# Two biases folded into weights and the skip half of a gate moved to the edge stage, in a graph layer on one Trainium2 core

## The edit

- The bias of Q goes into its weights: the transposed normalised tile gets 1 added (on ScalarE in the high part, on VectorE in the low part), and the weights get (bias less their column sum) / 256 added. As normalised rows sum to zero, the product is the same. The feed-forward bias is folded in the same way, and the second normalisation now subtracts its mean explicitly: VectorE computes minus mean times scale (`mb`), and ScalarE adds it.
- The gate's part that depends on x_r becomes a column of the skip weights. The edge stage's matmul has 386 columns (one is padding), and the table row has 129 numbers. In combine the gate's reduction runs over 129 numbers: 128 messages and the column.
- The setup prepares the folded weights.

```diff
--- before.py
+++ after.py
...
+GW = C + 1
...
                 nc.vector.tensor_reduce(ffn_mean[:], ffn_nat[:], AX_X, ALU.add).then_inc(ffn_centred, 1)
                 dve.wait_ge(ffn_centred, 1)
-                nc.vector.tensor_scalar(ffn_less[:], ffn_mean[:], -1.0 / D, None, ALU.mult).then_inc(ffn_centred, 1)
+
+                nc.vector.scalar_tensor_tensor(out=ffn_sum[:], in0=ffn_mean[:], scalar=-1.0, in1=ffn_b[:],
+                                               op0=ALU.mult, op1=ALU.add).then_inc(ffn_centred, 1)
                 dve.wait_ge(ffn_centred, 2)
+                nc.vector.tensor_scalar(ffn_less[:], ffn_sum[:], 1.0 / D, None, ALU.mult).then_inc(ffn_centred, 1)
+                dve.wait_ge(ffn_centred, 3)
...
-                nc.vector.tensor_scalar(b_rows[:, 0, :], b_rows[:, 0, :], 1.0, None, ALU.add).then_inc(parts, 1)
+                nc.vector.tensor_scalar(b_q[:], b_q[:], 1.0, None, ALU.add).then_inc(parts, 1)
                 dve.wait_ge(parts, 1)
-
+                dve.wait_ge(q_summed, 1)
+
+                nc.vector.scalar_tensor_tensor(out=q_mid[:], in0=psG[:, 0:D], scalar=-1.0, in1=b_q[:],
+                                               op0=ALU.mult, op1=ALU.add).then_inc(q_folded, 1)
+                dve.wait_ge(q_folded, 1)
+                for c in range(DC):
+                    nc.vector.scalar_tensor_tensor(out=mixq_b[:, c, :], in0=q_mid[:], scalar=1.0 / D,
+                                                   in1=mixq[:, c, :], op0=ALU.mult, op1=ALU.add).then_inc(q_folded, 1)
+                dve.wait_ge(q_folded, 1 + DC)
...
+                nc.vector.memset(fused_s[:, :, GW:], 0.0)
+                nc.vector.tensor_copy(fused_s[:, :, 1:GW], fused).then_inc(gates, 1)
+                nc.vector.tensor_tensor(skip_gate[:], wbeta[:, 1, :], wbeta[:, 2, :], ALU.subtract).then_inc(gates, 1)
+                nc.vector.tensor_copy(K.b_skip[:, 1:GW], K.b_kvqs[:, 3 * C:4 * C]).then_inc(gates, 1)
+                nc.vector.tensor_tensor(K.gate_w[:, 0:C], wbeta[:, 0, :], wbeta[:, 2, :], ALU.add)
+                nc.vector.memset(K.gate_w[:, C:GW], 1.0)
+                dve.wait_ge(gates, 3)
+                for c in range(DC):
+                    nc.vector.tensor_tensor(gate_prod[:, c, :], fused_s[:, c, 1:GW], skip_gate[:], ALU.mult
+                                            ).then_inc(gates, 1)
+                nc.vector.tensor_tensor(gate_prod[:, DC, :], K.b_skip[:, 1:GW], skip_gate[:], ALU.mult).then_inc(gates, 1)
+                dve.wait_ge(gates, 4 + DC)
+                nc.vector.tensor_reduce(gate_sum[:], gate_prod[:], AX_X, ALU.add).then_inc(gates, 1)
+                dve.wait_ge(gates, 5 + DC)
+                nc.vector.tensor_copy(K.b_skip[:, 0:1], gate_sum[:, DC:DC + 1])
+                nc.vector.tensor_copy(fused_s[:, :, 0], gate_sum[:, 0:DC]).then_inc(gates, 1)
+                dve.wait_ge(gates, 6 + DC)
+
+                nc.vector.tensor_copy(K.mixks.high[:, :, D:], fused_s[:]).then_inc(split, 1)
                 dve.wait_ge(split, 11)
-                nc.vector.tensor_tensor(K.mixks.low[:, :, D:D + C], fused, K.mixks.high[:, :, D:D + C], ALU.subtract
+                nc.vector.tensor_tensor(K.mixks.low[:, :, D:], fused_s[:], K.mixks.high[:, :, D:], ALU.subtract
                                         ).then_inc(split, 1)
-
-                nc.vector.tensor_tensor(K.gate_w[:, 0, :], wbeta[:, 0, :], wbeta[:, 2, :], ALU.add)
-                nc.vector.tensor_tensor(K.gate_w[:, 1, :], wbeta[:, 1, :], wbeta[:, 2, :], ALU.subtract)
...
+                pe.wait_ge(ones_set, 2)
+                pe.wait_ge(cols_copied, 3)
+                for c in range(DC):
+                    mm = nc.tensor.matmul(psG[:, 0:D], all_ones[:], mixq[:, c, :], start=(c == 0), stop=(c == DC - 1))
+                mm.then_inc(q_summed, 1)
+                pe.wait_ge(ffn_centred, 3 + DC)
...
@@ -832,8 +881,8 @@
                     if g == 0:
                         st.wait_dma_free(dve, skip_out)
                     nc.vector.tensor_tensor(
-                        skip[st.s][:, 2 * g:2 * g + 2, :], psK[:, :, D:D + C],
-                        K.b_kvqs[:, 3 * C:4 * C].rearrange("p (a d) -> p a d", a=1).to_broadcast([P, 2, C]),
+                        skip[st.s][:, 2 * g:2 * g + 2, :], psK[:, :, D:D + GW],
+                        K.b_skip[:].rearrange("p (a d) -> p a d", a=1).to_broadcast([P, 2, GW]),
                         ALU.add).then_inc(skip_added, 1)
                     nc.vector.tensor_tensor(
                         z1[st.s][:, 2 * g:2 * g + 2, :], psK[:, :, 0:D],
@@ -944,7 +993,7 @@
                             for n in range(2):
                                 for c in range(DC):
                                     rows = (slice(None), c, slice((2 * g + n) * P, (2 * g + n + 1) * P))
-                                    mm = split_matmul(nc, psK[:, n, 0:D + C], xnT[mid.s], K.mixks, rows, (slice(None), c),
+                                    mm = split_matmul(nc, psK[:, n, 0:D + GW + 1], xnT[mid.s], K.mixks, rows, (slice(None), c),
                                                       start=(c == 0), stop=(c == DC - 1))
                             mm.then_inc(k_done, 1)
                         if g == 0 and st.ahead(1).valid():
...
-        ax = [t.sb(f"cb_ax{s}", [P, HT, 2, C]) for s in range(8)]
+        ax = [t.sb(f"cb_ax{s}", [P, HT, C + GW]) for s in range(8)]
...
-                    sp.dma_start(ax[slot][:, :, 1, :], half_rows(K.skip_tab, st)).then_inc(skip_in[slot], 16)
+                    sp.dma_start(ax[slot][:, :, C:], half_rows(K.skip_tab, st)).then_inc(skip_in[slot], 16)
...
@@ -1461,12 +1511,12 @@
                         dif_of.wait_dma(pool, skip_in)
                         dif_of.wait_dma(pool, agg_in, HT)
                         dif_of.wait_free(pool, S["o"])
-                        nc.gpsimd.tensor_tensor(dif[dif_of.s][:], ax[dif_of.slot(8)][:, :, 1, :],
-                                                ax[dif_of.slot(8)][:, :, 0, :], ALU.subtract).then_inc(S["dif"], 1)
+                        nc.gpsimd.tensor_tensor(dif[dif_of.s][:], ax[dif_of.slot(8)][:, :, GW:],
+                                                ax[dif_of.slot(8)][:, :, 0:C], ALU.subtract).then_inc(S["dif"], 1)
                     if a.valid():
                         a.wait(pool, S["db"], HT)
                         a.wait_free(pool, S["O"])
-                        nc.gpsimd.tensor_tensor(o[a.s][:], dif[a.s][:], ax[a.slot(8)][:, :, 0, :], ALU.add
+                        nc.gpsimd.tensor_tensor(o[a.s][:], dif[a.s][:], ax[a.slot(8)][:, :, 0:C], ALU.add
                                                 ).then_inc(S["o"], 1)
                 sweep(pool, 2 * NU, 8, 5, body, cycle=8, apart=K.pool_waits)
 
@@ -1482,8 +1532,7 @@
                         st.wait_dma(dve, agg_in, HT)
                         st.wait_free(dve, S["ge"])
                     nc.vector.tensor_tensor_reduce(
-                        out=gp[st.s][:, n, :], in0=ax[st.slot(8)][:, n, :, :].rearrange("p a c -> p (a c)"),
-                        in1=K.gate_w[:].rearrange("p a c -> p (a c)"), scale=1.0, scalar=0.0,
+                        out=gp[st.s][:, n, :], in0=ax[st.slot(8)][:, n, 0:GW], in1=K.gate_w[:], scale=1.0, scalar=0.0,
                         op0=ALU.mult, op1=ALU.add, accum_out=gs[st.s][:, n:n + 1]).then_inc(S["gs"], 1)
 
                 def body(st):
@@ -1508,8 +1557,9 @@
                     if st.valid():
                         st.wait(dve, S["Th"])
                         st.wait_free(dve, S["q"])
-                        nc.vector.tensor_tensor(xnT[st.s].low[:], psT[:], xnT[st.s].high[:], ALU.subtract
-                                                ).then_inc(S["Tl"], 1)
+                        nc.vector.scalar_tensor_tensor(out=xnT[st.s].low[:], in0=psT[:], scalar=1.0,
+                                                       in1=xnT[st.s].high[:], op0=ALU.add, op1=ALU.subtract
+                                                       ).then_inc(S["Tl"], 1)
                     if d.valid():
                         d.wait(dve, S["x1"])
                         for n in range(HT):
@@ -1550,8 +1600,15 @@
                     if m.valid():
                         m.wait(dve, S["Mh"])
                         m.wait_free(dve, S["Y"])
-                        nc.vector.tensor_tensor(xmT[m.s].low[:], psM[:], xmT[m.s].high[:], ALU.subtract
-                                                ).then_inc(S["Ml"], 1)
+                        nc.vector.scalar_tensor_tensor(out=xmT[m.s].low[:], in0=psM[:], scalar=1.0,
+                                                       in1=xmT[m.s].high[:], op0=ALU.add, op1=ALU.subtract
+                                                       ).then_inc(S["Ml"], 1)
+                    if d.valid():
+                        d.wait(dve, S["rs"])
+                        d.wait_free(dve, S["xm"], HT)
```

(96 more changed lines are left out.)

## The computation

```python
xn = layernorm(x)                                  # x: (50000, 256)
# graph attention, 4 heads of 32
m = xn @ W_n2m.T                                   # (50000, 128)
q, k, v = m @ Wq.T + bq, m @ Wk.T + bk, m @ Wv.T + bv
e = (edge_attr @ W_edge.T) @ We.T
alpha = segment_softmax(sum_head(q[dst] * (k[src] + e)) * scale, dst)
out = segment_sum((v[src] + e) * alpha, dst)
x_r = m @ Wskip.T + bskip
beta = sigmoid(concat([out, x_r, out - x_r]) @ Wbeta.T)
gnn = (beta * x_r + (1 - beta) * out) @ W_m2n.T
# linear attention, 8 heads of 32
Q, K, V = phi(xn @ wq + bq), phi(xn @ wk + bk), xn @ wv + bv    # phi = elu + 1
mix = (Q @ (K.T @ V) / (Q @ sum(K) + 1e-6)) @ wo + bo
x = x + gnn + mix
x = x + layernorm(x) @ W_ffn.T + b_ffn
```

## Baseline

| | |
|---|---|
| median of 3 runs | 3509.99 us (3507.61 to 3518.74) |
| profiled execution | 3497.06 us, span 3495.2 us |
| busy over the span | PE 88%, PEld 79%, DVE 85%, ACT 55%, POOL 68% |
| granted TensorE clock, mean | 0.971 |

### Profiler output for the unedited kernel

The page is one execution under the profiler, slowest core; times in us unless marked ns, Lnnn a source line. Parts: engine busy times, 40 slices in busy tenths (PEclk is TensorE's granted clock), DMA queues, the critical chain, the costliest instruction groups (busy, mean ns, idle before and its releaser), DMA issues. The chain is left out here.

```text
span 3495.2 us, 82573 instructions
## 1 busy us (share of the span) xinstructions
PE 3062.2 (88%) x20325; PEld 2765.3 (79%) x20349; DVE 2960.9 (85%) x8073; ACT 1931.1 (55%) x4227; POOL 2382.7 (68%) x2687
## 2 busy tenths in 40 slices
PE   3777888799999999999246659999999999999999
PEld 2555666698888888888224449999999999999998
DVE  4666788688888888888777769999999999999998
ACT  2555666333323333223035558777777777777776
POOL 3767788677777777777123337777777777777775
PEclk9999999999999999999668989999999999999999
DMA  3999999765656665655149953333333333333432
GB/s 107 200 195 205 225 240 235 208 198 189 193 189 194 191 195 190 191 187 175 34 123 184 213 150 104 111 112 111 108 108 108 111 113 109 108 108 110 111 110 75
DMA packets 317926, 535.66 MB, mean 153 GB/s; under 512 B 72724, under 2 KB 141868, under 8 KB 317680
## 3 DMA queue, kind: packets, MB, share of 16 engines
q1 hardware_dynamic: 261428, 432.03, 44.9%
q0 software_dynamic: 56448, 103.06, 12.1%
HBM read 326.85 MB, written 208.03 MB: 153 GB/s over the span
## 5 line engine op out<-in xcount | busy, mean ns | idle before, releaser
L791 POOL DMA_INDIRECT at_kv<-kv_tab,at_idx x392 | 399.7, 1020 | 120.2 <-issue 119.2
L1437 POOL DMA_INDIRECT cb_ax<-run_tab,cb_last_edge x392 | 386.0, 985 | 132.1 <-issue 109.2
L797 POOL DMA_INDIRECT at_qd<-q_tab,at_idx x392 | 374.2, 955 | 119.6 <-issue 114.4
L998 ACT ACTIVATE at_ex<-at_z,minus_one 128x512 f32<-128x512 f32 x196 | 142.0, 724 | 428.3 <-DVE at_z L838 428.3
L960 PE MATMUL at_acc<-at_xn,at_phi 128*128 128x257 f32 x1568 | 372.2, 380 | 0.0
L225 POOL DMA_INDIRECT pos_tab<-pj_pos x294 | 300.0, 1020 | 79.9 <-issue 68.3
L179 PE MATMUL at_psK<-mixks_high,at_xnT_low 128*128 128x384 f32 x784 | 297.1, 379 | 41.4 <-DVE at_z L838 41.3
L960 PEld LDWEIGHTS at_acc<-at_xn,at_phi 128*128 128x128 f32 x1568 | 288.5, 190 | 32.5
L592 DVE TENSOR_TENSOR pj_pr<-pj_psP,b_kvqs 128x512 f32<-128x512 f32 (+1 forms) x392 | 191.1, 550 | 116.3 <-DMA q_tab<-pj_pr 115.3
L671 ACT ACTIVATE pj_xn<-pj_x,pj_mr 128x256 f32<-128x256 f32 x392 | 214.3, 596 | 114.4 <-DVE pj_mr L600 114.2
L180 PE MATMUL at_psK<-mixks_low,at_xnT_high 128*128 128x384 f32 x784 | 264.9, 338 | 0.0
(11 more groups left out here) (275 smaller groups left out, 11262.4 us busy)
## 6 DMA issues: line engine op xcount, KB each, us to landing
pj_x<-in_x_dram SPq DMA_DIRECT2D x98, 512.0 KB, 7.2
kv_tab<-pj_pr SPq DMA_DIRECT2D x98, 512.0 KB
at_x<-in_x_dram SPq DMA_DIRECT2D x98, 512.0 KB
cb_x<-in_x_dram SPq DMA_DIRECT2D x196, 256.0 KB, 3.2
out_dram<-cb_y SPq DMA_DIRECT2D x196, 256.0 KB
q_tab<-pj_pr SPq DMA_DIRECT2D x98, 256.0 KB
vj_tab<-at_vj SPq DMA_DIRECT2D x98, 256.0 KB, 2.2
skip_tab<-at_skip SPq DMA_DIRECT2D x98, 256.0 KB
```

The lines of the kernel that those rows point to most:

```text
L791: nc.gpsimd.indirect_dma_start(out=kv[st.slot(6)][:, n, :], out_offset=None, in_=K.kv_tab[:, :], in_offset=bass.IndirectOffsetOnAxis(ap=id ...
L797: nc.gpsimd.indirect_dma_start(out=qd[st.slot(6)][:, n, :], out_offset=None, in_=K.q_tab[:, :], in_offset=bass.IndirectOffsetOnAxis(ap=idx ...
L1437: nc.gpsimd.indirect_dma_start(out=ax[st.slot(8)][:, n, 0, :], out_offset=None, in_=K.run_tab[:, :], in_offset=bass.IndirectOffsetOnAxis(a ...
```

## A guess before measuring

It took combine to be bound by TensorE and VectorE, with VectorE becoming the limit: 0.16 us over 196 half units, 31 us, less 3 for edge stage and setup, gives 28 us. Forecast 3481 us, 3460 to 3502 in 8 of 10 cases.

## Measured

Slower: a run takes 3.5% more time than it did.

The kernel became slower: 3633.3 us (3625.61 to 3639.88) against 3508.8 us (3501.73 to 3518.74), ratio 1.0352, 95% interval 1.0318 to 1.0386. That is 124.5 us more where 28 us less was forecast.

A forecast was written before the change was run, and what follows sets the result against it.

The forecast's parts named there:

- Combine is bounded by TensorE and close behind by VectorE: Combine stage, 2100 to 3400 us: TensorE 1299 us busy of 1300, VectorE 1280, so both are near their limit.
- TensorE falls to about 6.7 us a half unit: Combine, TensorE: two of three 512-column bias matmuls per half unit go, about 0.23 us each, leaving about 6.7 us.
- A gate reduction takes 290 ns on 129 numbers: Combine, VectorE: each of two gate reductions shrinks from 256 to 129 elements, 416 to 290 ns, saving 0.25 us in all.
- The new small operation costs 0.16 us: Combine, VectorE: the mean term adds one tiny operation of 0.16 us, leaving a net saving of 0.09 us.
- VectorE has 6.98 us of work left: Combine, per half unit: VectorE becomes the limit with 6.98 us of work; with a little waiting, 7.02 us instead of 7.18.
- ScalarE pays 0.4 us and stays off the limit: Combine, ScalarE: bias operands in two normalising activations and two high-part copies raise about 5.7 us a half unit to 6.1.
- Edge stage 2 us, setup 0 to 2 us: Edge stage: two more columns in 24 matmuls a unit cost 2 us over 98 units; setup costs 0 to 2 us.
- The slower way: Combine: longer ScalarE operations hold back the high-part copy VectorE awaits, 0.25 us per half unit, near 3524 us; slower: 0.06.
- The wait that the prediction had feared: Combine: VectorE waits for ScalarE's next high-part copy, held back by longer ScalarE operations; a stall of 0.25 us per half unit.

## Afterwards

### Why the prediction was wrong

The main cause: the small new VectorE operation (minus mean times scale, two numbers per partition) takes 1.13 us instead of 0.16, since it streams two inputs from SBUF and GpSimd's 1.26 us low-part subtraction, which starts just before it in every half unit, keeps it out until its end. With this operation alone left out (ScalarE adding a constant in its place), the kernel took 3420.6 us instead of 3633.3: 213 us over 196 half units, 1.09 us each. In the trace it holds VectorE up for 1.06 us on average, from its start to the next operation's (as from 3005.53 to 3006.61). The rest of the change was worth 81 us, from 3501.9 us for the kernel before, as measured beside it, to 3420.6.

That GpSimd is what holds it: with GpSimd's subtraction cut to four numbers and VectorE's program untouched, the kernel took 3509.1 us, and the operation 0.15 us where it started ahead of GpSimd's next operation and 0.65 us, to that one's end, where it started behind. That its two streamed inputs are what lets it be held: written as two operations, with the scale as a per-partition scalar, it ran at 0.32 us for both in the middle of the subtraction. Each of the two also works on one number instead of two, which was not tried by itself.

Point by point:

- *Combine is bounded by TensorE and close behind by VectorE.* Right. The kernel before had TensorE busy for 1299 us of 1300 and VectorE for 1280; with the operation left out both are busy for 1196 us or more of 1200.
- *TensorE falls to about 6.7 us a half unit.* Right: without the operation the half unit takes 6.69 us, and TensorE is busy all of it.
- *A gate reduction takes 290 ns on 129 numbers.* Right: 274 ns, from 416.
- *The new small operation costs 0.16 us.* This is the step that failed: it cost 1.06 to 1.09. The figure came from a row of the same size, but of another form: one streamed input, and no large GpSimd operation beside it. Nothing was asked about what GpSimd does at that moment, though the operation waits for GpSimd's power, and GpSimd's next instruction is the subtraction. The order of the program fixed the collision. Where it is not held, the operation adds only 0.06 us from start to start, so the time would have been some 12 us above 3420.6 (an estimate): about 69 us gained, not 28.
- *VectorE has 6.98 us of work left.* Too much, even without the hold: it came out at about 6.75 (6.69 and 0.06). A row gives the duration of a record, and records of VectorE overlap, so the small operation's 0.16 was 0.10 too dear; and of the 7.18 us before, about 0.19 was waiting (an estimate), not 0.11: the step behind the residual addition took 0.79 us on average where it takes 0.60 without a wait.
- *ScalarE pays 0.4 us and stays off the limit.* Right in size: the activation with a bias operand took 593 ns where the copy with a scale took 496, the high-part copy 670 ns where it had been 588, and its busy time over the span rose from 1931 to 2005 us, 0.37 us a half unit.
- *Edge stage 2 us, setup 0 to 2 us.* Not contradicted, but not shown: combine began 2.7 us later, and with the same stages ahead of it, it began anywhere from 2093.4 to 2115.5 us in the executions of the other variants measured beside them.
- *The slower way: the operation delays ScalarE by its place between GpSimd's power and the activation, 3524 us.* The place was right and the mechanism wrong. When ScalarE did not wait for the result, the kernel still took 3625.9 us. VectorE's own time is lost: in the changed kernel its low part starts 0.35 us behind the end of the high-part copy (median of 39 half units), so it does not wait for that copy.

The Trainium skill, "SBUF — State Buffer", section "Who interferes with whom", states that VectorE and GpSimd share one pair of SBUF ports, that a VectorE instruction with two SBUF inputs contends with a GpSimd instruction that reads SBUF, and that whichever comes second blocks until the first is done. For the small operation the traces agree, on that it is held and until when; that it is a port is nothing that they show. Beside GpSimd's power on two numbers, which reads SBUF too, they do not: gate reductions, with two SBUF inputs, started while it was under way and kept their 0.27 us. The numbers of the small operation: 1.16 us ending with the subtraction, 0.65 us ending with the next GpSimd operation once the subtraction was cut to four numbers, 0.15 us when it came ahead of that one, and 0.32 us for two operations in the form with one streamed input, in the middle of the subtraction.

Moving the term to GpSimd, with nothing left out, gave 3463.1 us against 3501.9, ratio 0.9882. That is 43 us above the kernel without the term. The wait that the prediction had feared shows here: ScalarE waits for the term, its next high-part copy comes late, and VectorE's low part starts 0.03 us behind the end of that copy (median of 43 half units), where it has 0.37 us to spare without the term. VectorE's step ahead of the low part takes 0.75 us instead of 0.61, which over 196 half units is some 27 us of the 43 (an estimate); the rest stays open.

### What to carry to other kernels

An operation's price is that of its form and its moment, not of its size: before a small VectorE operation is put behind a GpSimd result, look in the timeline at what GpSimd does next, and count how many inputs the small operation streams from SBUF. If the two coincide, give it a per-partition scalar or a PSUM operand in place of the second stream, or compute it on GpSimd. Both have a price of their own: here the first came with stalls at the loop's turn (ratio 1.0079 to the kernel before, in place of a gain), and only the second made the change pay (0.9882). On an engine that is at its limit, such a hold costs in full: about 1.08 us times 196 here, though the operation moves two numbers.

### What the runs showed of the hardware

- Beside GpSimd's 128x512 subtraction the exclusion went by the operands: the operation with two streamed SBUF inputs was held (1.13 us on average), one streamed input with a per-partition scalar was not (two operations in 0.32 us), nor was one SBUF with one PSUM input (0.68 us, with and without it).
- Not every GpSimd record holds VectorE: in the changed kernel 75 of 315 gate reductions, which stream two SBUF inputs, started while the power on two numbers (0.79 us on average) was under way, as at 3349.07 us, 0.07 us behind its start, and took 0.27 us like the others. With the subtraction cut to four numbers, the small operation took 0.15 us across its end. Why is not shown.
- One streamed input does not keep an operation clear of everything on GpSimd: with the mean term on GpSimd, the two-number VectorE operations `cb_ve` and `cb_ge`, whose other operands are constants, took up to 0.36 us instead of 0.16, and each of the 261 longer than 0.2 us ended within 0.04 us of the end of a GpSimd gather. The next operation still started 0.07 us behind.
- With the mean term as two VectorE operations instead of one, eight more in the loop body, the instruction queue moved 143 packets instead of 33, and VectorE had 20 stalls of 2.1 to 2.6 us in 1200 us, one at each turn of the loop. That the length of the loop is the reason was not tried by itself.
